# Weights as raw half tiles split on chip, first inputs in spare buffers, last output products in two parts

### What is the reference?

```python
q = hidden_state @ Wq + bq                       # 512 x 1024 a batch
k = encoder_hidden_state @ Wk + bk               # 512 x 256
v = encoder_hidden_state @ Wv + bv               # 512 x 256
scores = jnp.einsum('bkgld,bksd->bkgls', q, k) * scale
scores = scores + encoder_attention_mask[:, :, None, :, :]
attn = jax.nn.softmax(scores, axis=-1)
out = jnp.einsum('bkgls,bksd->bkgld', attn, v)
out = out.transpose(0, 3, 1, 2, 4).reshape(b, l, H)
out = out @ Wo + bo
x = out + hidden_state
mu = jnp.mean(x, axis=-1, keepdims=True)
var = jnp.var(x, axis=-1, keepdims=True)
return (x - mu) * jax.lax.rsqrt(var + EPS) * gamma + beta
```

### What was edited?

Weights are held as raw half tiles (four of the eight input chunks) in five buffers: a raw half is loaded into the place of its low part, ScalarE copies it to the high part (`w_hi`), and GpSimd subtracts that in place (`w_lo`). This is done for every half tile of every batch. Weights come straight from the inputs in the prologue and batch 0 and from then on from `w_d`, which is filled by copies from DRAM to DRAM (`relay`). In the prologue the inputs land in buffers that are not yet in use (`probs`, `pv_sb`, `x_raw`), and the split context has a place over the later `turned_p` (`first_c`). Batch 0 has its projection tiles spread from window 0 on, none empty, with the next batch's kv and Q tiles earlier. In the last batch each output tile is made in two parts: `h` over the first four groups during attention, kept in a spare buffer with its bias, and `e` over the last four groups, added to it on VectorE; the last batch's rows pass from `o_sb` to the ring without DRAM. The ring has 11 places, not 12. The table of places is new, with one set of places each for the prologue, batch 0, batch 1, the middle batches and the last; the new tables are left out here but for the planned starts of the batches (`BASE`).

```diff
+BASE = {1: 282.15, 2: 485.62, 3: 693.35, 4: 901.08, 5: 1108.81, 6: 1316.54, 7: 1525.15}
...
-MID = {0: "q4 q5", 1: "q6 q7", 2: "o0 o1 o2", 3: "o3 o4 o5", 4: "o6 o7", 5: "kv0 kv1 kv2", 6: "kv3 Q0", 7: "Q1 Q2 Q3"}
-TILES = {"mid": MID,
-         "first": {**MID, 0: "q1 q2 q3", 1: "q4 q5", 2: "q6 q7", 3: "", 4: ""},
-         "last": {**MID, 5: "", 6: "", 7: ""}}
...
+WINDOWS = {
+    "pro": {-1: "kv0 Q0 kv1 kv2 kv3"},
+    "first": {0: "q1 q2", 1: "q3 q4", 2: "q5 q6", 3: "q7 kv0", 4: "kv1 kv2", 5: "kv3 Q0", 6: "Q1 Q2", 7: "Q3"},
+    "mid": {0: "q4 q5", 1: "q6 q7", 2: "o0 o1 o2", 3: "o3 o4 o5", 4: "o6 o7", 5: "kv0 kv1 kv2", 6: "kv3 Q0",
+            7: "Q1 Q2 Q3"},
+    "last": {0: "q4 q5", 1: "q6 q7", 2: "o0 o1 o2", 3: "o3 o4 o5", 4: "o6 o7", 5: "h0 h1 h2", 6: "h3 h4 h5",
+             7: "h6 h7", 8: "e0 e1 e2 e3 e4 e5 e6 e7"},
+}
...
-    SLOTS = 12
+    SLOTS = 11
+    NW = 5
...
-        w_sb = sb("w_sb", [P, 2, 2, 2, KD // 2, P], F32R)
+        with nc.sbuf_tensor("w_raw", [P, NW, 2, KD // 2, P], F32) as w_raw:
+            pass
+        w_sb = sb("w_sb", [P, NW, 2, KD // 2, P], F32R)
...
+        with nc.sbuf_tensor("first_c", [P, KD, 2, L], F32R) as first_c:
+            pass
...
+        def direct(t, what):
+            return t == -1 or t == 0 and what in ("q", "kv")
...
+        def chunk_at(t, what, d):
+            if (t, what) == (-1, "C"):
+                return [first_c[:, d, i, :] for i in range(2)]
+            n = PLACE[t, what, d] % SLOTS
+            return [ring_hi[:, n, :], ring_lo[:, n, :]]
+        def used_up(eng, t, what, d):
+            n = PLACE.get((t, what, d), -1) - SLOTS
+            if n >= 0:
+                u, old, i = RING[n]
+                last = {"C": (u, "kv", 3), "X": (u + 1, "q", 7), "O": (u, "o", 7)}[old]
+                half_used(eng, last + (i // 4,))
...
+        def half_used(eng, x):
+            eng.wait_ge((c_half, c_full)[x[3]][x[2] % 2], HALF[x])
...
+        def first_raw(what, half):
+            return {("C", 0): probs[:, 0, :, :].rearrange("p h s -> p (h s)"),
+                    ("C", 1): probs[:, 1, :, :].rearrange("p h s -> p (h s)"),
+                    ("X", 0): pv_sb[:, :, :].rearrange("p r l -> p (r l)"),
+                    ("X", 1): x_raw[:, :, :, :].rearrange("p b l f -> p (b l f)")}[what, half]\
+                .rearrange("p (l f) -> p l f", f=128)
+        def partial(m):
+            if m < 4:
+                return x_raw[:, m // 2, 8 * (m % 2):8 * (m % 2 + 1), :].rearrange("p l f -> p (l f)")
+            return part[:, m - 4, :] if m < 6 else part_hi[:, m - 6, :].bitcast(F32)
...
+                if t == -1:
+                    i = p + (2 if what == "X" else 0)
+                    for r in range(4):
+                        sp.dma_start(first_raw(what, p)[32 * r:32 * (r + 1), :, :],
+                                     rows[:, :, 256 * r + 128 * p:256 * r + 128 * (p + 1)]).then_inc(first_in[i], 16)
+                    return
+                n = 8 * t + (4 if what == "X" else 0) + p
+                sp.wait_ge(x_turned, 16 + max(0, 2 * (n - 1)))
...
+            def rows_of(i):
+                w, m = (wk, i) if i < 2 else (wv, i - 2) if i < 4 else (wq, i - 4)
+                return [a[:, :, m * P:(m + 1) * P] for a in w.rearrange("(r k p) c -> r p k c", r=4, p=32)]
+            def relay(i):
+                to = w_d[i].rearrange("p (k c) -> p k c", k=KD)
                 if i >= 12:
                     m = i - 12
                     sp.dma_start(to, wo.rearrange("(k p) c -> p k c", p=P)[:, :, m * P:(m + 1) * P])\
-                      .then_inc(raw_in[i % 4], 16)
+                      .then_inc(relay_o, 16)
                     return
-                w, m = (wk, i) if i < 2 else (wv, i - 2) if i < 4 else (wq, i - 4)
-                rows = w.rearrange("(r k p) c -> r p k c", r=4, p=32)
-                for r in range(4):
-                    sp.dma_start(to[32 * r:32 * (r + 1), :, :], rows[r][:, :, m * P:(m + 1) * P])\
-                      .then_inc(raw_in[i % 4], 16)
-            def keep_w(i):
-                sp.wait_ge(w_lo_done, value(i + 1))
-                for half in range(2):
-                    sp.dma_start(w_d[i, half], w_sb[:, i % 2, half, :, :, :].bitcast(F32)
-                                 .rearrange("p a k c -> p (a k c)")).then_inc(w_stored[i % 2], 16)
+                for r, rows in enumerate(rows_of(i)):
+                    sp.dma_start(to[32 * r:32 * (r + 1), :, :], rows).then_inc(relay_in, 16)
 
             def load_w(t, what, m, half):
-                c = m % 2
-                no = tile_no(t, what, m)
-                sp.wait_ge((c_half, c_full)[half][c], value(no - 1))
-                if isinstance(t, int) and t <= 1:
-                    sp.wait_ge(w_stored[c], 320)
-                sp.dma_start(w_sb[:, c, half, :, :, :].bitcast(F32).rearrange("p a k c -> p (a k c)"),
-                             w_d[W_ID[what] + m, half]).then_inc(w_in[c][half], 16)
+                n = WEIGHT[t, what, m, half]
+                if n >= NW:
+                    half_used(sp, halves[n - NW])
+                to = w_raw[:, n % NW, 1, :, :]
+                i = weight_id(what, m)
+                if direct(t, what):
+                    for r, rows in enumerate(rows_of(i)):
+                        sp.dma_start(to[32 * r:32 * (r + 1), :, :], rows[:, 4 * half:4 * (half + 1), :])\
+                          .then_inc(w_in[n % NW], 16)
+                    return
+                if t <= 1:
+                    if i < 12:
+                        sp.wait_ge(relay_in, 768)
+                    else:
+                        sp.wait_ge(relay_o, 128)
+                sp.dma_start(to.rearrange("p k c -> p (k c)"), w_d[i][:, 512 * half:512 * (half + 1)])\
+                  .then_inc(w_in[n % NW], 16)
 
...
+                if kind == "w_lo":
+                    n = WEIGHT[t, e[1], e[2], e[3]]
+                    pool.wait_ge(w_hi_done, n + 1)
+                    nc.gpsimd.tensor_tensor(w_sb[:, n % NW, 1, :, :], w_raw[:, n % NW, 1, :, :],
+                                            w_sb[:, n % NW, 0, :, :].bitcast(F32), ALU.subtract).then_inc(w_lo_done, 1)
...
+                elif kind == "x_lo" and t >= 0 and e[1:] != ["E", 7]:
+                    x = (t, e[1], e[2])
+                    hi, lo = chunk_at(*x)
+                    pool.wait_ge(hi_done, CHUNK[x])
+                    nc.gpsimd.tensor_tensor(lo, o_sb[:, :] if e[1] == "E" else x_t[:, TURN[x] % 2, :], hi.bitcast(F32),
+                                            ALU.subtract).then_inc(lo_done, 1)
...
+                if kind == "w_hi":
+                    x = (t, e[1], e[2], e[3])
+                    n = WEIGHT[x]
+                    act.wait_ge(w_in[n % NW], W_IN[x])
+                    nc.scalar.activation(w_sb[:, n % NW, 0, :, :], w_raw[:, n % NW, 1, :, :], ACT.Copy)\
+                      .then_inc(w_hi_done, 1)
...
+                    what, d = e[1:]
+                    x = (t, what, d)
+                    if what in "CX":
+                        act.wait_ge(x_turned, x_no(*x))
+                    elif what == "O":
+                        act.wait_ge(o_in[d % 2], 16 * (4 * row_batch(t, what) + d // 2 + 1))
+                    else:
+                        act.wait_ge(normed, group(t, d) + 1)
+                    used_up(act, *x)
+                    nc.scalar.activation(chunk_at(*x)[0], o_sb[:, :] if what == "E" else x_t[:, TURN[x] % 2, :],
+                                         ACT.Copy).then_inc(hi_done, 1)
...
+                    elif what == "h":
+                        if m < 4:
+                            act.wait_ge(x_turned, 16 * NB)
+                        else:
+                            act.wait_ge(part_stored[c], STORED[t, "q", 6 + c][0])
+                        to, scale, bias = partial(m), 1.0, bo_c[:, m:m + 1]
...
+                    g = e[1]
+                    G = group(t, g)
+                    dve.wait_ge(sel_done, G + 1)
+                    dve.wait_ge(rbc_out, G + 1)
+                    if t == NB - 1 and g > 0:
+                        dve.wait_ge(lo_done, CHUNK[t, "E", g - 1])
+                    else:
+                        wait(dve, out_stored, 16 * G)
                     nc.vector.tensor_tensor(o_sb[:, :], O_ps[:, :], r_all[:, :], ALU.mult).then_inc(normed, 1)
+                elif kind == "keep" and e[1] == "e":
+                    m = e[2]
+                    c = m % 2
+                    half_used(dve, (t, "e", m, 1))
+                    if m >= 2:
+                        dve.wait_ge(y_turned, NG * t + m - 1)
+                    nc.vector.tensor_tensor(yT_sb[:, c, :], C[c][:, :], partial(m), ALU.add).then_inc(c_free[c], 1)
...
             def project(t, what, m, a, b):
                 c = m % 2
-                no = tile_no(t, what, m)
-                source = INPUT[what]
-                split = isinstance(t, int) and (t == -1 or t == 0 and what == "q")
-                if a == 0:
```

(257 more changed lines are left out.)

1558 lines of the change are left out of this document (921 added, 637 removed), and 249 rows, old and new, of the table PLACES.

### Where does the old version spend its time?

One profiled execution on the slowest core, in us unless ns is written; L12 is line 12 of the kernel. 1 busy time (PEld: TensorE's weight loads), 2 busy tenths in 40 slices (PEclk: granted clock), 3 DMA queues, 4 the chain that ended last, 5 costly groups with the idle time before them and its releaser, 6 DMA issues. The chain is left out here.

```text
span 1944.9 us, 39176 instructions
## 1 busy us (share of the span) xinstructions
PE 1678.2 (86%) x14080; PEld 1140.4 (59%) x14080; DVE 1509.0 (78%) x2776; ACT 1224.5 (63%) x2877; POOL 545.5 (28%) x408
## 2 busy tenths in 40 slices
PE   4478499899989999899989999899989999998675
PEld 3255155566566666566656666566666666665254
DVE  3257688788978898788978898688978898878823
ACT  2157567666767668566767568576767668656621
POOL 2124333111532127121432127121532127200500
PEclk9679689999899999999999999999999999999678
DMA  9789887866797687967797687877797687854233
GB/s 195 190 239 258 256 224 242 241 194 191 227 292 233 183 229 255 262 198 195 226 292 234 190 229 246 260 213 200 223 297 230 194 222 263 277 163 149 93 130 108
DMA packets 314786, 425.20 MB, mean 219 GB/s; under 512 B 160736, under 2 KB 181216, under 8 KB 314592
## 3 DMA queue, kind: packets, MB, share of 16 engines
q1 hardware_dynamic: 314592, 422.69, 74.4%
HBM read 321.92 MB, written 100.66 MB: 217 GB/s over the span
## 5 line engine op out<-in xcount | busy, mean ns | idle before, releaser
L1121 PE MATMUL bank<-ring_hi,w_sb 128*128 128x512 f32 x2560 | 880.0, 409 | 80.8 <-issue 37.2
L961 ACT ACTIVATE probs<-bank,shift 128x512 f32<-128x512 f32 x1024 | 693.8, 690 | 198.8 <-DVE shift L1034 165.0
L1034 DVE CUSTOM_DVE_ANT_0 bank<-bank,mask_l 128x512 f32<-128x512 f32 x1024 | 685.1, 707 | 114.9 <-PE bank L1160 112.9
L1043 DVE STREAM_TRANSPOSE turned_p<-probs 128x2048 f32<-128x2048 f32 x256 | 586.1, 2300 | 182.9 <-PE bank L1211 133.9
L1121 PEld LDWEIGHTS bank<-ring_hi,w_sb 128*128 128x128 f32 x2560 | 493.1, 194 | 245.0 <-issue 95.3
L1121 PE MATMUL bank<-ring_lo,w_sb 128*128 128x512 f32 x1280 | 516.1, 403 | 0.4 <-issue 0.4
L1160 PE MATMUL bank<-k_stack,q_stack 96*128 96x512 f32 x1024 | 406.6, 443 | 80.0 <-ACT probs L961 55.7
L1211 PE MATMUL bank<-turned_p,v_all 32*32 32x512 f32 x8192 | 309.2, 633 | 67.4 <-DVE turned_p L1043 38.5
L847 POOL TENSOR_TENSOR ring_lo<-x_t,ring_hi 128x512 fp32r<-128x512 f32 x176 | 224.3, 1287 | 388.1 <-ACT ring_hi L906 388.1
L1160 PEld LDWEIGHTS bank<-k_stack,q_stack 96*128 96x128 f32 x1024 | 195.8, 198 | 225.8 <-ACT probs L961 117.6
L1121 PEld LDWEIGHTS bank<-ring_lo,w_sb 128*128 128x128 f32 x1280 | 249.8, 195 | 50.6 <-issue 0.8
(11 more groups left out here) (38 smaller groups left out, 752.2 us busy)
## 6 DMA issues: line engine op xcount, KB each, us to landing
w_sb<-w_d SPq DMA_DIRECT2D x296, 512.0 KB, 5.1
q_stack<-q_hi_d SPq DMA_DIRECT2D x128, 256.0 KB, 4.6
w_d<-w_sb SPq DMA_DIRECT2D x40, 512.0 KB, 4.9
x_raw<-in_ctx_dram SPq DMA_DIRECT2D x128, 128.0 KB, 4.2
x_raw<-in_x_dram SPq DMA_DIRECT2D x128, 128.0 KB, 3.8
q_hi_d<-part_hi SPq DMA_DIRECT2D x64, 256.0 KB, 5.1
q_lo_d<-part SPq DMA_DIRECT2D x64, 256.0 KB, 6.1
v_all<-v_d SPq DMA_DIRECT2D x256, 64.0 KB, 2.4
```

The costliest lines, as they stand in the source:

```text
L961: nc.scalar.activation(probs[:, st % 2, h, :], S_ps[h][:, :], ACT.Exp, scale=-1.0, bias=shift[:, g % 2, i:i + 1], accum_out=sums[:, g % 2, ...
L1034: nc.vector.tensor_tensor_reduce(out=S_ps[h][:, :], in0=S_ps[h][:, :], in1=mask_l[:, st, :], scale=-1.0, scalar=HIGHEST, op0=ALU.add, op1= ...
L1043: nc.vector.transpose(turned_p[:, :, :, st, :].rearrange("p j h c -> p h j c"), probs[:, st % 2, :, :].rearrange("p h (j c) -> p h j c", c ...
L1121: mm = nc.tensor.matmul(C[c][:, :], w, xx[:, slot(source, d), :], start=(n == 0), stop=(n == 23))
```

### What were the times without the change?

| what | value |
|---|---|
| median of three runs | 1947.62 us (1947.4 to 1959.03) |
| profiled execution: its own time / its span | 1946.71 us / 1944.9 us |
| busy: TensorE matmul / weight load | 86% / 59% |
| busy: VectorE / ScalarE / GpSimd | 78% / 63% / 28% |
| queue of data moves, share of 16 engines | 74.4% |
| read from / written to memory | 321.92 MB / 100.66 MB |
| `w_sb<-w_d`, weight loads of 512 KB | 296, 5.1 us from issue to landing |
| ScalarE copy of 128 x 512 (ring_hi) | 632 ns |
| GpSimd subtraction of 128 x 512 (ring_lo) | 1287 ns |

### Did it help?

The kernel now needs 5.5% less time.

The changed kernel takes 1845.55 us (median of four runs, 1840.51 to 1847.9), where the kernel before took 1950.39 us in the same four rounds: a ratio of 0.9452, 95% interval 0.9414 to 0.949. The profiled execution took 1845.23 us, with a span of 1843.4 us, 101.5 us less than the 1944.9 us before.

A forecast was written before the change was run, and what follows sets the result against it. The prediction took TensorE to nearly set the pace in the batches. Savings of 28 us at the start, 37 at the end and 46 in the batches sum to 111, giving 1,835 us, between 1,780 and 1,885.

The forecast's parts named there:

- The start: Before the first score: no input waits for a recycled buffer any more, scores from 66 us, 28 us saved.
- The batches: Steady stretch: new order and refill give back about 6 of 16 us TensorE idle a batch, 7 x 6.5 = 46 saved.
- The end: Output product: half tiles run earlier (22 us), last rows skip DRAM (most of 15 us); 37 us saved.
- The price of the split: Each batch: 40 half tiles add 25 us on ScalarE, 51 on GpSimd; ScalarE about 80% busy, still under TensorE.
- The feared hold-up of ScalarE by late weights: Batches: late-weight copies delay exponentials, subtractions delay products; 20 us a batch, about 1,995 us; slower by over 1%: 0.04.

### Why was the prediction right?

The forecast was 1,835 us between 1,780 and 1,885; measured were 1845.55 us, a ratio of 0.9452 (0.9414 to 0.949).

The main cause is the new order of the work, with the buffers that allow it, not the split that names the change. With the split taken out, both weight parts loaded from DRAM again and the order kept, the kernel took 1836.0 us, ratio 0.9414 (0.9383 to 0.9445). By the two traces TensorE's idle time fell from 266.7 to 195.7 us, 71 of the 101.5 us gained in span. The other 30.5 us are busy time of the same 14,080 matmuls, at a mean granted clock of 0.963 instead of 0.929. No term of the forecast's sum names that part.

- The start was forecast to give 28 us, with scores from 66 us, because no input would wait for a recycled buffer any more. They came at 79.2 us, 15 us earlier than before. This is the term that was mis-sized, and most of what it gave came another way: up to the first score TensorE was idle for 50.1 us, before for 53.6, but busy for 29.1 us instead of 40.8 with nearly the same matmuls (118 and 120). These ran after 3 waits instead of 18, and at a granted clock of 1.00 instead of 0.84; which of the two did more is not separated. ScalarE first waited for the bias columns, to 30.23 us, while the context rows had been there since 8.73 us. With only that wait moved later, the first score came at 66.2 us with 34.5 us idle before it, and the kernel took 1828.06 us. The forecast had read the buffers and not what stands first in ScalarE's order.
- The batches were forecast to give 46 us, 6.5 in each of seven; the seven stretches to batch 7's first group gave 49.2. The sum held, the spread did not, so that it held is partly luck: 9.2 in batch 0, 16.8 in batch 1 and 23.2 in the next five. With batch 0's tiles put back late and batch 1 in the middle order the kernel took 1859.92 us, so about 16 of those first 26 us are the early filling; what gave the rest was not isolated.
- In the steady batches the idle TensorE time was indeed what was given back: in batches 2 to 6 it fell from 74.9 to 52.4 us, while the busy time stayed (1013.5 and 1012.8 us). In 800 us of them its waits on the projection for which the profile shows no releaser (the one followed up was a late buffer) fell from 19.8 to 1.3 us and those for the transposed probabilities from 12.0 to 2.1; new waits of 8.8 and 3.0 us for GpSimd's subtractions came in. Lighter traffic alone, in the old order, took the kernel before to 1918.24 us, ratio 0.9841, with 63.0 us of idle time in batches 2 to 6; moving only the eight loads that made its longest wait gave 0.9839, with 67.8 us there. Each eases the old order, and neither alone replaces the new one; both together were not tried. How much each of its moves, or the five half buffers, is worth was not tried either.
- The end was forecast to give 37 us, 22 by half tiles that run during attention and most of 15 by rows that no longer pass through DRAM; it gave 33.5, 7.1 in the last batch's attention and 26.4 behind it. With the last tiles in one part again the kernel took 1868.27 us, 22.7 more; the stretch behind the last group took 18.2 us more, and attention was no shorter for it (176.9 against 175.4 us). So the 22 us for the half tiles were about right. In that same kernel, whose rows do not pass through DRAM either, the end was 8.2 us shorter than before the change, which is nearer to half of the 15 us; the rows were not run by themselves.
- The price of the split was forecast as 25 us of ScalarE and 51 of GpSimd a batch, with ScalarE about 80% busy, which TensorE would cover. It did: ScalarE is busy for 630 of 800 us, 79%, and without the split the kernel was not faster beyond the intervals. The feared hold-up of ScalarE by late weights shows as 5.4 us in those 800. The subtraction of one 128 x 512 tile takes 1.29 us on GpSimd and 0.69 us on VectorE, which does it for the first inputs. The Trainium skill, "GPSIMD Engine Reference", section "4.1 Engine selection", puts GpSimd at about twice the time of VectorE for two inputs; this trace agrees (1.9). TensorE waited for the weights' subtractions for 3.0 of those 800 us.

### What carries over to other kernels?

When engines run in a fixed order, look at the first wait of each engine and at what stands behind each transfer in the issuing queue, before counting bytes: moving one wait for 10 KB of biases was worth 17.5 us. Work that a bound engine can do early, in time it is idle for another reason, cost next to nothing here, as the half tiles and the early tiles of batch 0 show. To learn whether lighter traffic or a new order made the gain, put the traffic back and keep the order. And where a stretch gets shorter, split it into idle and busy time before you name the reason: most of what made the first score earlier was shorter busy time for the same matmuls, not less waiting.

### What was unexpected of the hardware?

- Issuing a transfer is not always quick. In the kernel before, eight loads of 128 KB took 13.55 us to issue, with no semaphore wait shown for that queue from 990 to 1010 us, while the transfer engines were about 95% busy; four of the same loads took 1.9 to 2.6 us where they stood later in the steady batches. What stood behind them in the order started late. Busy transfer engines alone are not shown to be the reason: in the kernel after they were 93% busy from 925 to 960 us, and issues of other transfers took about 0.3 to 0.7 us each there.
- The granted clock of TensorE was lower where it was idler in batch 0. From 200 to 250 us it was 0.60 in the kernel before, where TensorE was busy for 25.0 of 50 us (first row), and 0.88 in the kernel after, where it was busy for 42.4 (second row). Both are means of its two levels, 1.2 and 2.4 GHz: more of the idler stretch lay at the lower one.

```profile
200.00:250.00 50.00, 25.04 (x193) 10.44 (x209) 34.71 (x63) 28.06 (x68) 14.83 (x8) 0.60 0.88 254
```

```profile
200.00:250.00 50.00, 42.36 (x384) 25.39 (x383) 33.45 (x57) 29.70 (x70) 18.98 (x17) 0.88 0.88 210
```

- Extra work can cost less than its own time. In attention of the last batch TensorE had 96 more matmuls with the half tiles (first row) than without (second row), and was busy only 11.2 us longer, at a granted clock of 0.95 instead of 0.86; behind attention, where the other kernel has them, 96 matmuls more made it busy for 19.6 us longer (56.2 and 36.7). Busy time is modelled, so overlap between matmuls may be part of this.

```profile
1608.20:1783.60 175.40, 157.08 (x1455) 104.99 (x1454) 148.40 (x283) 137.17 (x328) 81.35 (x61) 0.95 0.40 118
```

```profile
1612.80:1789.70 176.90, 145.90 (x1359) 90.74 (x1358) 148.41 (x283) 128.34 (x312) 71.03 (x53) 0.86 0.35 105
```
